# Latent attention on one NeuronCore: the rotated query part of two heads in one projection, its high and low parts stacked, and 1/rowsum at the residual add

## The chip, the cores and the metric

One core of a Trainium2 chip runs the whole program, one launch. The metric is the device time of that launch in microseconds, lower is better.

## What is computed

Four blocks in a row over x of 4 sequences of 512 tokens with 512 features, each block behind a layer norm and added to x: window attention, a ternary MLP, a multi-head latent attention, and a mixture of experts. The change is in the third. Cut to what matters:

```python
q = rmsnorm(h @ Wq_a, q_norm_w) @ Wq_b               # 384 -> 16 heads x (128 + 64)
q_pass, q_rot = q[..., :128], q[..., 128:]
kv = rmsnorm(h @ Wkv_a, kv_norm_w) @ Wkv_b           # 128 -> 16 heads x (128 + 128)
k_pass, v = kv[..., :128], kv[..., 128:]
k_rot = (h @ Wk_rope)[:, :, None, :]                 # one for all heads
q_rot, k_rot = apply_rope(q_rot, cos, sin), apply_rope(k_rot, cos, sin)
# apply_rope: concat([x1 * c - x2 * s, x2 * c + x1 * s])
scores = einsum(concat(q_pass, q_rot), concat(k_pass, k_rot)) / sqrt(192)
att = softmax(where(tril, scores, -inf));  y = (att @ v) @ Wo
```

## The kernel before

All matrix products are in float32 accuracy by a split: each operand has a high part (fp32r) and a low part (what is left), and `three` (L1593) issues three matmuls, high x high, high x low and low x high.

`latent_projections` leaves, for all 2048 tokens, the turned latents `lat_hi` and `lat_lo`: five slabs of 128 rows, three of the normed query latent, one of the normed key/value latent, and one of the rotated keys, which holds the 64 rotated key features twice. `make_latent` writes those two copies.

`latent_attention` goes through 64 steps, 16 heads by 4 sequences, the sequence fastest. Per head, Wq and Wk are combined (`make_wp`, at the end of the head before's second step) and Wv and Wo (`make_wvo`, at the end of its third). Each step of TensorE works on four steps of the pipeline at once, in this order:

- `scores` of the step before: for each of four query tiles (128 to 512 keys wide) three matmuls of q against the latent slab and three of z against the rope slab
- `turn`: ten transposes of the probabilities two steps back
- `outputs` three steps back: four tiles of 512 columns, twelve matmuls, into banks 6, 7, 0, 1
- `project` of this step: nine matmuls of 512 columns for q (bank 2), then nine for z (bank 6)
- `mix` two steps back: values by turned probabilities, twelve matmuls into bank 7

z holds the rope part: rows 0 to 63 are the raw rope features, rows 64 to 127 the same with the halves swapped (the weights hold them twice), and one VectorE multiplication with `rotate` (cosines above, sines below) makes `zf`; the sum of the two is left to the matmul, as the keys stand there twice. ScalarE then makes `z_hi`, VectorE `z_lo`.

VectorE's order in a step is: `o_lo`, the four masks with the row minimum (into `probs`), three `pt_lo`, the reciprocal of the row sums and four multiplications of the probabilities with it, four residual adds from PSUM into `x_res`, `zf`, `q_lo`, `z_lo`, and in some steps the splits of the next head's weights. ScalarE: `o_hi`, four exponentials with row sums, three `pt_hi`, `q_hi`, `z_hi`, and weights. SP loads each next head's weights, 768 KB, into one buffer, as soon as the one before has been split.

The first eight steps, the last eight and the three behind them are written out; a loop of eight steps stands between. Each engine has its own queue in the order written, and semaphores count what is done.

Of the kernel before, what the change touches and what calls it, by code (L numbers as in the profile page):

```python
# [20 lines left out]
P = 128  # L21
# [943 lines left out]
L_HEADS = 16  # L965
# [56 lines left out]
def latent_projections(nc, x_res, ident, lat_hi, lat_lo, v_hi, v_lo, wqa, wkr, norm_w, key_cos, key_sin,  # L1022
# [4 lines left out]
    with ExitStack() as ctx:  # L1027
# [167 lines left out]
        def _(dve):  # L1195
# [25 lines left out]
            def make_latent(t, par):  # L1221
# [8 lines left out]
                dve.wait_ge(rot_ready, 3 * t + 3)  # L1230
                for c in range(2):
                    o = Q_LORA + KV_LORA + ROPE * c
                    dve.tensor_tensor(latent[:, par, o:o + ROPE], rot[:, par, 0, :], rot[:, par, 1, :], ALU.add)\
                       .then_inc(latent_ready, 1)
# [83 lines left out]
def latent_attention(nc, x_res, ident, lat_hi, lat_lo, v_hi, v_lo, w_raw, head_w, causal, rotation):  # L1318
# [3 lines left out]
    with ExitStack() as ctx:  # L1322
# [8 lines left out]
        wr_hi = sb("d_wr_hi", [P, 2, KQ * P], F32R)  # L1331
        wr_lo = sb("d_wr_lo", [P, 2, KQ * P], F32R)
# [5 lines left out]
        rotate = sb("d_rotate", [P, SEQ])  # L1338
        q_hi = sb("d_q_hi", [P, 2, SEQ], F32R)
        q_lo = sb("d_q_lo", [P, 2, SEQ], F32R)  # L1340
        zf = sb("d_zf", [P, SEQ])
        z_hi = sb("d_z_hi", [P, 2, SEQ], F32R)
        z_lo = sb("d_z_lo", [P, 2, SEQ], F32R)
# [5 lines left out]
        rinv = sb("d_rinv", [P, 2, TPB])  # L1349
# [20 lines left out]
        q_lo_ready = sem("d_q_lo_ready")  # L1370
        zf_ready = sem("d_zf_ready")
        z_hi_ready = sem("d_z_hi_ready")
        z_lo_ready = sem("d_z_lo_ready")
        scores_ready = sem("d_scores_ready")
# [3 lines left out]
        probs_ready = sem("d_probs_ready")  # L1378
# [29 lines left out]

        def prepares(s, b):

            return s.b == b and begun(s) and not (isinstance(s.j, int) and s.off >= STEPS - BATCH)
# [3 lines left out]
        @block.sync  # L1415
        def _(sp):
            sp.dma_start(mask[:], causal).then_inc(tables_loaded, 16)
            sp.dma_start(rotate[:], rotation).then_inc(tables_loaded, 16)
            with sp.Fori(1, L_HEADS) as h:

                sp.wait_ge(keys_lo, h)
                sp.wait_ge(rope_lo, h)
                sp.wait_ge(values_lo, h)
                sp.dma_start(w_raw[:], head_w[bass.ds(h, 1)].rearrange("a p n -> p (a n)")).then_inc(w_loaded, 16)
            sp.wait_ge(w_loaded, 16 * (L_HEADS - 1))

        @block.scalar
        def _(act):
            def split_keys(h, slot, first=False):
# [4 lines left out]
                act.activation(wr_hi[:, slot, :], w_raw[:, H_WR:H_WV], ACT.Copy).then_inc(rope_hi, 1)  # L1434
# [20 lines left out]
            def step(s):  # L1455
# [22 lines left out]
                if begun(s):  # L1478
                    act.wait_ge(q_made, s.count(1, 1))
                    act.activation(q_hi[:, s.off % 2, :], psum[:, L_Q_BANK, :], ACT.Copy).then_inc(q_hi_ready, 1)  # L1480
                    act.wait_ge(zf_ready, s.count(1, 1))
                    act.activation(z_hi[:, s.off % 2, :], zf[:], ACT.Copy).then_inc(z_hi_ready, 1)
# [8 lines left out]
        def _(dve):  # L1491
            def split_keys(h, slot):
# [3 lines left out]
                dve.wait_ge(rope_hi, h.count(1, 1))  # L1496
                dve.tensor_tensor(wr_lo[:, slot, :], w_raw[:, H_WR:H_WV], wr_hi[:, slot, :].bitcast(F32),
                                  ALU.subtract).then_inc(rope_lo, 1)
# [21 lines left out]
            keep_wvo(h0, 0)  # L1520

            def step(s):
# [12 lines left out]
                if begun(n):  # L1535
# [3 lines left out]
                    for i in range(TPB):  # L1539
# [6 lines left out]
                           .then_inc(masked_ready, 1)  # L1546
                if begun(e):
# [4 lines left out]
                if begun(n):  # L1552
                    dve.wait_ge(exp_ready, n.count(TPB, TPB))
                    dve.reciprocal(rinv[:, n.off % 2, :], rowsum[:, n.off % 2, :]).then_inc(rinv_ready, 1)
                    dve.wait_ge(rinv_ready, n.count(1, 1))
                    for i in range(TPB):
                        c, w = SCORE_OFFSET[i], P * (i + 1)
                        part = probs[:, n.off % 2, c:c + w]
                        dve.tensor_scalar(part, part, rinv[:, n.off % 2, i:i + 1], None, ALU.mult)\
                           .then_inc(probs_ready, 1)  # L1560
                if begun(o):
                    for i, bank in enumerate(L_OUT_BANKS):
                        dve.wait_ge(out_ready, o.count(TPB, i + 1))

                        if started(o, BATCH):
                            dve.wait_ge(added, o.count(TPB, i + 1 - TPB * BATCH))
                        tile = x_res[:, o.b * TPB + i, :]
                        dve.tensor_tensor(tile, psum[:, bank, :], tile, ALU.add).then_inc(added, 1)  # L1568
                if begun(s):
                    dve.wait_ge(z_made, s.count(1, 1))  # L1570
                    if started(s, 1):
                        dve.wait_ge(z_hi_ready, s.count())
                        dve.wait_ge(z_lo_ready, s.count())
                    dve.tensor_tensor(zf[:], psum[:, L_Z_BANK, :], rotate[:], ALU.mult).then_inc(zf_ready, 1)
                    dve.wait_ge(q_hi_ready, s.count(1, 1))
                    dve.tensor_tensor(q_lo[:, s.off % 2, :], psum[:, L_Q_BANK, :], q_hi[:, s.off % 2, :].bitcast(F32),
                                      ALU.subtract).then_inc(q_lo_ready, 1)
                    dve.wait_ge(z_hi_ready, s.count(1, 1))
                    dve.tensor_tensor(z_lo[:, s.off % 2, :], zf[:], z_hi[:, s.off % 2, :].bitcast(F32),
# [922 lines left out]
```

## Time and profile before

| | |
|---|---|
| median of 3 runs | 2698.24 us (2697.94 to 2702.15) |
| the profiled execution, its own time | 2698.22 us |
| its span, first to last instruction | 2696.5 us |
| TensorE busy | 2340.3 us, 87% of the span |
| VectorE busy | 1510.3 us, 56% |
| ScalarE busy | 1057.0 us, 39% |
| mean granted TensorE clock | 0.95 of full |

The profile is of one execution. Busy time counts the instructions themselves, not waits. Matmuls overlap one another, so the duration of one is longer than the distance from its start to the next one's. The latent attention is about a third of the span.

### The profile page before, as it was taken

The numbers are of one execution on the slowest core, as the hardware profiler recorded it, in microseconds if no ns is written. First come the engines' busy times: TensorE is split into PE (matmuls) and PEld (weight loads), VectorE is DVE, ScalarE is ACT, GpSimd is POOL, SyncE is SP. The second block draws the span as 40 slices with busy tenths as digits, with TensorE's granted clock in tenths as the row PEclk, the third lists the DMA queues.
The fourth block names the chain that finished last, engine by engine and source line by source line (L and its number), as shares of the span: only waits on it lengthen the run. The fifth ranks groups of instructions, "written<-read, shape, count | busy, mean of one in ns | idle before, by whom it ended". The sixth has DMA issues, their size and how long they took to land. (4 is left out here: it accounts for less than half of the span.)

```text
span 2696.5 us, 41224 instructions
## 1 busy us (share of the span) xinstructions
PE 2340.3 (87%) x12766; PEld 1931.9 (72%) x12767; DVE 1510.3 (56%) x3375; ACT 1057.0 (39%) x2352; POOL 340.1 (13%) x462
## 2 busy tenths in 40 slices
PE   5787786599996699999999999999676999999996
PEld 4566564477775578888888888888465787787884
DVE  4544644767665557676767776776552323223335
ACT  3654744244434443434343434343521323223321
POOL 0100101434322200000000000000343000000024
PEclk8889889799998899999999999999888999999998
DMA  5242323200001000000000000000365313214136
GB/s 175 79 125 53 104 67 130 78 0 0 0 1 37 18 15 12 13 12 23 12 12 12 12 12 12 12 12 1 112 212 204 109 62 111 91 54 148 54 103 205
DMA packets 68736, 168.72 MB, mean 63 GB/s; under 512 B 7472, under 2 KB 23856, under 8 KB 65072
## 3 DMA queue, kind: packets, MB, share of 16 engines
q1 hardware_dynamic: 52544, 110.08, 13.1%
q0 software_dynamic: 16112, 57.68, 6.5%
q8 instruction: 37, 0.61, 0.1%
q14 instruction: 43, 0.35, 0.0%
HBM read 102.72 MB, written 49.28 MB: 56 GB/s over the span
## 5 line engine op out<-in xcount | busy, mean ns | idle before, releaser
L2275 PE MATMUL e_psum<-e_w_hi,e_xt_hi 128*128 (+1 forms) x560 | 227.7, 407 | 21.9 <-DVE e_xt_lo L2223 9.5
L2275 PE MATMUL e_psum<-e_w_hi,e_xt_lo 128*128 (+1 forms) x560 | 221.1, 395 | 0.0
L2275 PE MATMUL e_psum<-e_w_lo,e_xt_hi 128*128 (+1 forms) x560 | 220.8, 394 | 0.0
L1472 ACT ACTIVATE d_probs<-d_probs,d_low 128x128 f32<-128x128 f32 (+3 forms) x256 | 142.9, 559 | 165.4 <-DVE d_low L1543 165.4
L366 DVE CUSTOM_DVE_ANT_0 a_masked<-a_psum,a_mask 128x256 f32<-128x256 f32 (+3 forms) x256 | 114.7, 486 | 105.7 <-PE a_psum L478 98.8
L2251 DVE TENSOR_TENSOR e_product<-e_gated,e_psum 128x512 f32<-128x512 f32 x70 | 48.1, 686 | 222.7 <-PE e_psum L2275 219.3
L1543 DVE CUSTOM_DVE_ANT_0 d_probs<-d_psum,d_mask 128x128 f32<-128x128 f32 (+3 forms) x256 | 118.3, 490 | 95.9 <-PE d_psum L1593 91.6
L1568 DVE TENSOR_TENSOR x_res<-d_psum,x_res 128x512 f32<-128x512 f32 x256 | 158.7, 681 | 1.1 <-PE d_psum L1593 1.1
L490 PE MATMUL a_psum<-ident,a_probs 128*128 128x128 f32 x640 | 97.0, 308 | 64.9 <-DVE a_probs_t L381 41.4
L1550 DVE TENSOR_TENSOR d_pt_lo<-d_psum,d_pt_hi 128x512 fp32r<-128x512 f32 (+1 forms) x192 | 103.7, 595 | 86.9 <-ACT d_pt_hi L1477 86.9
L311 ACT ACTIVATE a_probs<-a_masked,a_low 128x256 f32<-128x256 f32 (+3 forms) x256 | 140.4, 561 | 8.6 <-DVE a_low L366 8.6
L2275 PEld LDWEIGHTS e_psum<-e_w_hi,e_xt_hi 128*128 128x128 f32 x560 | 106.9, 191 | 44.8 <-issue 14.1
L490 PEld LDWEIGHTS a_psum<-ident,a_probs 128*128 128x128 f32 x640 | 83.1, 159 | 77.8 <-ACT a_probs_t L287 49.3
L1964 POOL DMA_DIRECT2D e_raw<-d_weights_dram x3 | 2.6, 856 | 994.2 <-POOLq L68 994.2
L2260 DVE TENSOR_TENSOR e_ht_lo<-e_psum,e_ht_hi 128x512 fp32r<-128x512 f32 x70 | 48.4, 691 | 140.5 <-ACT e_ht_hi L2095 140.2
L2275 PEld LDWEIGHTS e_psum<-e_w_hi,e_xt_lo 128*128 128x128 f32 x560 | 106.5, 190 | 23.3
L2275 PEld LDWEIGHTS e_psum<-e_w_lo,e_xt_hi 128*128 128x128 f32 x560 | 107.0, 191 | 20.5
L2275 PE MATMUL e_psum<-e_w_hi,e_ht_hi 128*128 (+1 forms) x280 | 117.2, 419 | 3.3 <-issue 1.9
L2074 ACT ACTIVATE e_xt_hi<-e_psum 128x512 fp32r<-128x512 f32 x70 | 41.9, 599 | 192.3 <-PE e_psum L2323 192.1
L1480 ACT ACTIVATE d_q_hi<-d_psum 128x512 fp32r<-128x512 f32 x64 | 38.3, 598 | 196.5 <-PE d_psum L1593 196.5
L911 PE MATMUL b_psum<-b_tern_fc,b_xq_hi 128*128 128x512 f32 x256 | 103.5, 404 | 13.1 <-DVE b_xq_lo L811 13.1
L2275 PE MATMUL e_psum<-e_w_hi,e_ht_lo 128*128 (+1 forms) x280 | 111.2, 397 | 0.0
(310 smaller groups left out, 6656.0 us busy)
## 6 DMA issues: line engine op xcount, KB each, us to landing
e_raw<-d_weights_dram POOLq DMA_DIRECT2D x27, 1024.0 KB, 7.4
e_xs<-slot_in SPq DMA_DIRECT2D x70, 256.0 KB, 2.7
slot_out<-e_ys SPq DMA_DIRECT2D x54, 256.0 KB, 2.0
slot_in<-zeros SPq DMA_DIRECT2D x4, 3328.0 KB, 15.8
head_raw<-c_heads_dram SPq DMA_DIRECT2D x16, 768.0 KB, 4.4
a_q_stack<-a_qk_hi SPq DMA_DIRECT2D x32, 256.0 KB, 3.7
a_xn<-b_weights_dram SPq DMA_DIRECT2D x8, 1024.0 KB, 7.5
b_raw<-b_weights_dram SPq DMA_DIRECT2D x8, 1024.0 KB, 4.9
```

The lines of the kernel that those rows point to most:

```text
L311: act.activation(probs[:, s % 2, o:o + w], masked[:, s % 2, o:o + w], ACT.Exp, bias=low[:, s % 2, i:i + 1], scale=-1.0, accum_out=rowsum[: ...
L366: dve.tensor_tensor_reduce(masked[:, h % 2, o:o + w], psum[:, bank, c:c + w], mask[:, o:o + w], -(HS ** -0.5), -MASKED, ALU.add, ALU.min, ...
L490: ins = pe.transpose(psum[:, bank, c + P * (i - j):c + P * (i - j + 1)], probs[:, h % 2, o:o + P], ident[:])
L911: ins = pe.matmul(psum[:, s, :], part[:, par, k, :], tern[FC][:, k, 512 * s:512 * s + 512], start=k == 0 and part is xq_hi, stop=k == KD - ...
L1472: act.activation(part, part, ACT.Exp, bias=low[:, n.off % 2, i:i + 1], scale=-1.0, accum_out=rowsum[:, n.off % 2, i:i + 1]).then_inc(exp_r ...
L1543: dve.tensor_tensor_reduce(probs[:, n.off % 2, c:c + w], psum[:, bank, at:at + w], mask[:, SEQ - w:SEQ], -((NOPE + ROPE) ** -0.5), -MASKED ...
L1550: dve.tensor_tensor(pt_lo[:, c:c + w], psum[:, bank, 0:w], pt_hi[:, c:c + w].bitcast(F32), ALU.subtract).then_inc(pt_lo_ready, 1)
L1568: dve.tensor_tensor(tile, psum[:, bank, :], tile, ALU.add).then_inc(added, 1)
L2074: act.activation(xt_hi[:], chunks(X_BANK), ACT.Copy).then_inc(xt_hi_ready, 1)
L2251: dve.tensor_tensor(product[:], gated[:], psum[:, GATE_BANK, :], ALU.mult).then_inc(product_ready, 1)
L2260: dve.tensor_tensor(ht_lo[:], chunks(H_BANK), ht_hi[:].bitcast(F32), ALU.subtract)\
L2275: ins = pe.matmul(out, a, c, start=first and i == 0, stop=last and i == 2)
```

## The change

The rope part of two heads of the same sequence is now projected at once: the 128 rows of `wr` are the 64 rope features of an even head and the 64 of the next odd one, interleaved in 32s, and nine matmuls (`project_pair`) serve both. `for_pair` names the steps that have one: the four steps of an even head. Its z block is issued one step ahead (behind `project` of the step before; the first ahead of all steps). `turn_z` on VectorE, also a step ahead, does the whole rotation in four operations: the product with the cosines, two products of 64 rows each that read the other half's partitions with the sines, and the sum. ScalarE copies `zf` into two tiles, `z_even` and `z_odd`; VectorE makes `z_lo` for both heads; and four SBUF to SBUF transfers on SP (32 rows, 64 KB each) put the low rows over the other head's rows in each tile. Each tile then holds, for its head, 64 high and 64 low rows, so that against the doubled keys two matmuls, with `lat_hi` and `lat_lo`, stand for three. The key's layout follows (halves in blocks of 32).

The probabilities are no longer scaled: `turn` waits for the exponentials alone, and the residual add becomes one operation that multiplies with `rinv` and adds; `rinv` is kept for four steps. `q_hi`, `q_lo` and the rope weights go from two buffers to one, and the rope weights are split once for two heads. SP's loop of loads is written into the steps, behind the transfers of the same step.

```diff
-                    o = Q_LORA + KV_LORA + ROPE * c
-                    dve.tensor_tensor(latent[:, par, o:o + ROPE], rot[:, par, 0, :], rot[:, par, 1, :], ALU.add)\
+                    dve.tensor_tensor(keys[:, c], first, second, ALU.add).then_inc(latent_ready, 1)
...
+        def for_pair(m):
+            return 0 <= m.off % Step.SPAN < BATCH and begun(m) and not (isinstance(m.j, int) and m.off >= STEPS)
...
 sp:
+            def step(s):
+                if for_pair(s):
+                    slot = s.off % 2
+                    wait_apart(sp, z_lo_ready, pairs(s, 1, 1))
+                    for stack, at, rows in ((z_even[:, slot, :], 32, 0), (z_even[:, slot, :], 96, 64),
+                                            (z_odd[:, s.b, :], 0, 32), (z_odd[:, s.b, :], 64, 96)):
+                        sp.dma_start(stack[at:at + 32, :].bitcast(F32), z_lo[rows:rows + 32, :].bitcast(F32)).then_inc(z_moved, 16)
+                if s.b == 3 and begun(s) and not (isinstance(s.j, int) and s.off >= STEPS - 2 * BATCH):
+                    load(Step2(s.head.j, s.head.off + 2))
...
 act, between o_hi and the exponentials:
+                if for_pair(s):
+                    act.wait_ge(zf_ready, pairs(s, 1, 1))
+                    act.activation(z_even[:, s.off % 2, :], zf[:], ACT.Copy).then_inc(z_hi_ready, 1)
+                    act.activation(z_odd[:, s.b, :], zf[:], ACT.Copy).then_inc(z_hi_ready, 1)
...
 dve:
+            def turn_z(m):
+                half = P // 2
+                turned_part = z_lo[:].bitcast(F32)
+                first = isinstance(m.j, int) and m.off == 0
+                dve.wait_ge(z_made, pairs(m, 1, 1))
+                if not first:
+                    dve.wait_ge(z_hi_ready, pairs(m, 2))
+                    dve.wait_ge(z_lo_ready, pairs(m))
+                    dve.wait_ge(z_moved, pairs(m, 64))
+                dve.tensor_tensor(zf[:], psum[:, L_Z_BANK, :], rotate[:, 0, :], ALU.mult).then_inc(z_turned, 1)
+                dve.tensor_tensor(turned_part[0:half, :], psum[half:P, L_Z_BANK, :], rotate[0:half, 1, :], ALU.mult)\
+                   .then_inc(z_turned, 1)
+                dve.tensor_tensor(turned_part[half:P, :], psum[0:half, L_Z_BANK, :], rotate[half:P, 1, :], ALU.mult)\
+                   .then_inc(z_turned, 1)
+                dve.wait_ge(z_turned, pairs(m, 3, 3))
+                dve.tensor_tensor(zf[:], zf[:], turned_part, ALU.add).then_inc(zf_ready, 1)
...
 dve, between the masks and pt_lo:
+                if for_pair(s):
+                    dve.wait_ge(z_hi_ready, pairs(s, 2, 2))
+                    dve.tensor_tensor(z_lo[:], zf[:], z_even[:, s.off % 2, :].bitcast(F32), ALU.subtract)\
+                       .then_inc(z_lo_ready, 1)
...
 dve, the row sums and the residual add:
-                        dve.tensor_scalar(part, part, rinv[:, n.off % 2, i:i + 1], None, ALU.mult)\
-                           .then_inc(probs_ready, 1)
-                        dve.tensor_tensor(tile, psum[:, bank, :], tile, ALU.add).then_inc(added, 1)
+                        dve.scalar_tensor_tensor(out=tile, in0=psum[:, bank, :], scalar=rinv[:, o.off % BATCH, i:i + 1],
+                                                 in1=tile, op0=ALU.mult, op1=ALU.add).then_inc(added, 1)
...
 dve, at the end of the step, behind q_lo (zf and z_lo of each step are gone there):
+                if for_pair(s.back(-1)):
+                    turn_z(s.back(-1))
...
 pe, scores:
-                pe.wait_ge(z_lo_ready, n.count(1, 1))
+                if for_pair(n):
+                    pe.wait_ge(z_moved, pairs(n, 64, 64))
+                stack = z_even[:, n.off % 2, :] if n.off // BATCH % 2 == 0 else z_odd[:, n.b, :]
-                    three(out, z_hi[:, n.off % 2, rows], z_lo[:, n.off % 2, rows], lat_hi[:, KQ + 1, ks],
-                          lat_lo[:, KQ + 1, ks], False, True).then_inc(scores_ready, 1)
+                    pe.matmul(out, stack[:, rows], lat_hi[:, KQ + 1, ks], start=False, stop=False)
+                    pe.matmul(out, stack[:, rows], lat_lo[:, KQ + 1, ks], start=False, stop=True)\
+                      .then_inc(scores_ready, 1)
...
 pe, step:
                 if begun(o):
+                    if for_pair(s):
+                        pe.wait_ge(z_turned, pairs(s, 3, 3))
                     outputs(o)
                 if begun(s):
                     project(s)
+                m = s.back(-1)
+                if for_pair(m):
+                    if m.b == 0:
+                        pe.wait_ge(rope_lo, pair_of(m.head, 1))
+                    if started(s, 3):
+                        pe.wait_ge(added, s.count(TPB, 1 - 3 * TPB))
+                    elif m.off > 0:
+                        pe.wait_ge(z_turned, pairs(s, 3, 3))
+                    project_pair(m)
                 if begun(e):
                     mix(e)
```

## Rows read from the trace of the kernel before

**Rows 1.** Busy time by engine in 1320 to 1440 us, granted clock, DMA share, GB/s.

```profile
1320.00:1440.00 120.00, 116.13 (x633) 99.33 (x633) 85.02 (x202) 48.57 (x122) 0.00 (x0) 1.00 0.04 13
```

**Rows 2.** Waits in 960 to 1900 us: us in total, times, longest.

```profile
PE d_psum L1593 <- DVE d_pre_lo L1507: 16.2, 15, 1.1
...
PE d_psum L1593 <- issue: 7.6, 21, 0.4
PE d_psum L1593 <- DVE d_z_lo L1579: 7.3, 13, 1.3
```

**Rows 3.** TensorE's timeline: start and duration in us, operation, idle time before.

```profile
1290.33 0.32 PE L1593 MATMUL d_psum<-lat_hi,d_q_hi 128*128 128x128 f32 x1 [0.50 <-DVE d_z_lo L1579]
...
1410.46 0.32 PE L1593 MATMUL d_psum<-lat_hi,d_q_hi 128*128 128x128 f32 x1 [0.50 <-DVE d_z_lo L1579]
...
1411.07 0.27 PE L1593 MATMUL d_psum<-lat_hi,d_z_lo 128*128 128x128 f32 x1
1411.18 0.33 PE L1593 MATMUL d_psum<-lat_hi,d_q_hi 128*128 128x256 f32 x1
...
1412.82 0.33 PE L1593 MATMUL d_psum<-lat_hi,d_z_lo 128*128 128x384 f32 x1
1412.99 0.39 PE L1593 MATMUL d_psum<-lat_hi,d_q_hi 128*128 128x512 f32 x1
...
1414.38 1.25 PE L1637 MATMUL d_psum<-ident,d_probs 128*128 128x128 f32 x10
1415.52 0.49 PE L1593 MATMUL d_psum<-d_wvo_hi,d_o_hi 128*128 128x512 f32 x1
...
1420.47 0.45 PE L1593 MATMUL d_psum<-lat_hi,d_wr_hi 128*128 128x512 f32 x1
...
1422.59 0.39 PE L1671 MATMUL d_psum<-d_pt_hi,v_hi 128*128 128x512 f32 x1
...
1424.34 0.27 PE L1671 MATMUL d_psum<-d_pt_hi,v_lo 128*128 128x128 f32 x1
1425.11 0.32 PE L1593 MATMUL d_psum<-lat_hi,d_q_hi 128*128 128x128 f32 x1 [0.50 <-DVE d_z_lo L1579]
```

**Rows 4.** VectorE's timeline in the step that starts at 1410.46 us.

```profile
1413.30 0.29 DVE L1543 CUSTOM_DVE_ANT_0 d_probs<-d_psum,d_mask 128x128 f32<-128x128 f32 x1 [1.98 <-PE d_psum L1593]
...
1414.68 0.69 DVE L1543 CUSTOM_DVE_ANT_0 d_probs<-d_psum,d_mask 128x512 f32<-128x512 f32 x1 [0.20 <-PE d_psum L1593]
...
1416.75 1.62 DVE L1550 TENSOR_TENSOR d_pt_lo<-d_psum,d_pt_hi 128x512 fp32r<-128x512 f32 x3 [1.37 <-ACT d_pt_hi L1477]
...
1418.49 1.27 DVE L1559 TENSOR_SCALAR d_probs<-d_probs,d_rinv 128x128 f32<-128x128 f32 x4
1419.68 2.47 DVE L1568 TENSOR_TENSOR x_res<-d_psum,x_res 128x512 f32<-128x512 f32 x4
...
1424.18 0.69 DVE L1579 TENSOR_TENSOR d_z_lo<-d_zf,d_z_hi 128x512 fp32r<-128x512 f32 x1
```

**Rows 5.** Groups of instructions by line and shape: count, busy us, mean ns.

```profile
L1482 ACT ACTIVATE d_z_hi<-d_zf 128x512 fp32r<-128x512 f32 x64 | 40.4, 632 | 146.6 <-DVE d_zf L1574 146.6
...
L2242 DVE SCALAR_TENSOR_TENSOR x_res<-e_rows,e_share_now,x_res 128x512 f32 x36 | 27.1, 753 | 12.0 <-DMA e_rows<-slot_out,e_result_row 10.4 <-DVE e_share_now L2235 0.8
```

**Rows 6.** DMA issues: KB each, median us to landing.

```profile
a_k_stack<-a_qk_lo SPq DMA_DIRECT2D x16, 64.0 KB, 2.0
```

**Rows 7.** SP's timeline at the start of the latent attention.

```profile
931.39 0.42 SPq L1418 DMA_DIRECT2D d_rotate<-c_rotation_dram  x1
```

**Rows 8.** TensorE's timeline at the stage's start and end.

```profile
949.44 0.30 PE L1593 MATMUL d_psum<-lat_hi,d_q_hi 128*128 128x128 f32 x1 [2.26 <-DVE d_z_lo L1579]
...
950.92 0.52 PE L1593 MATMUL d_psum<-lat_hi,d_q_hi 128*128 128x384 f32 x1
...
962.59 0.30 PE L1593 MATMUL d_psum<-lat_hi,d_q_hi 128*128 128x128 f32 x1 [1.31 <-DVE d_z_lo L1579]
...
1899.17 0.47 PE L1671 MATMUL d_psum<-d_pt_hi,v_hi 128*128 128x512 f32 x1 [2.59 <-DVE x_res L1568]
```

More of the change, by code:

```diff
@@ L1370, in latent_attention @@
         q_lo_ready = sem("d_q_lo_ready")
+        z_turned = sem("d_z_turned")
         zf_ready = sem("d_zf_ready")
@@ L1407, in started, with pairs, pair_of @@
             return not isinstance(s.j, int) or s.off >= n
+        def for_pair(m):
+            return 0 <= m.off % Step.SPAN < BATCH and begun(m) and not (isinstance(m.j, int) and m.off >= STEPS)
+        def pairs(m, each=1, more=0):
+            n = (m.off // Step.SPAN * BATCH + m.off % Step.SPAN) * each + more
+            return n if isinstance(m.j, int) else m.j * (BATCH * each) + n
+        def pair_of(h, more=0):
+            n = h.off // 2 + more
+            return n if isinstance(h.j, int) else h.j + n
         def prepares(s, b):
@@ L1417, in _, with load @@
             sp.dma_start(mask[:], causal).then_inc(tables_loaded, 16)
[L1418 to L1424, printed above, removed]
+            sp.dma_start(rotate[:], rotation.rearrange("(a p) n -> p a n", a=2)).then_inc(tables_loaded, 16)
+            def load(h):
+                wait_apart(sp, keys_lo, h.count())
+                if h.off % 2 == 1:
+                    wait_apart(sp, rope_lo, pair_of(h, 1))
+                wait_apart(sp, values_lo, h.count())
+                at = h.off if isinstance(h.j, int) else h.j * 2 + h.off
+                sp.dma_start(w_raw[:], head_w[bass.ds(at, 1)].rearrange("a p n -> p (a n)")).then_inc(w_loaded, 16)
+            def step(s):
[7 more added lines that the diff above has]
+                    load(Step2(s.head.j, s.head.off + 2))
+            load(Step2(0, 1))
+            run(sp, step)
             sp.wait_ge(w_loaded, 16 * (L_HEADS - 1))
+            sp.wait_ge(z_moved, 64 * BATCH * (L_HEADS // 2))
         @block.scalar
@@ L1553, in step @@
                     dve.wait_ge(exp_ready, n.count(TPB, TPB))
[L1554 to L1558, printed above, removed]
-                        dve.tensor_scalar(part, part, rinv[:, n.off % 2, i:i + 1], None, ALU.mult)\
-                           .then_inc(probs_ready, 1)
+                    if started(n, BATCH):
+                        dve.wait_ge(added, n.count(TPB, TPB - TPB * BATCH))
+                    dve.reciprocal(rinv[:, n.off % BATCH, :], rowsum[:, n.off % 2, :]).then_inc(rinv_ready, 1)
                 if begun(o):
@@ L1651, in project, with project_pair @@
                 toks = slice(s.b * SEQ, s.b * SEQ + SEQ)
-                for bank, hi, lo, made in ((L_Q_BANK, wp_hi, wp_lo, q_made), (L_Z_BANK, wr_hi, wr_lo, z_made)):
-                    if bank == L_Z_BANK and started(s, 3):
-                        pe.wait_ge(added, s.count(TPB, 1 - 3 * TPB))
-                    for k in range(KQ):
-                        ins = three(psum[:, bank, :], hi[:, slot, P * k:P * k + P], lo[:, slot, P * k:P * k + P],
-                                    lat_hi[:, k, toks], lat_lo[:, k, toks], k == 0, k == KQ - 1)
-                    ins.then_inc(made, 1)
+                for k in range(KQ):
+                    ins = three(psum[:, L_Q_BANK, :], wp_hi[:, slot, P * k:P * k + P], wp_lo[:, slot, P * k:P * k + P],
+                                lat_hi[:, k, toks], lat_lo[:, k, toks], k == 0, k == KQ - 1)
+                ins.then_inc(q_made, 1)
+            def project_pair(m):
+                toks = slice(m.b * SEQ, m.b * SEQ + SEQ)
+                for k in range(KQ):
+                    ins = three(psum[:, L_Z_BANK, :], wr_hi[:, P * k:P * k + P], wr_lo[:, P * k:P * k + P],
+                                lat_hi[:, k, toks], lat_lo[:, k, toks], k == 0, k == KQ - 1)
+                ins.then_inc(z_made, 1)
+            pe.wait_ge(rope_lo, 1)
+            project_pair(Step(0, 0))
             def mix(e):
@@ L2455, in head_weights @@
     half = NOPE + ROPE // 2
-    wr = np.concatenate([wq[:, :, NOPE:], wq[:, :, half:], wq[:, :, NOPE:half]], axis=2)
-    wr = wr.reshape(KQ, P, L_HEADS, P).transpose(2, 1, 0, 3).reshape(L_HEADS, P, KQ * P)
+    parts = (wq[:, :, NOPE:half], wq[:, :, half:])
+    wr = np.stack([part[:, c::2] for part in parts for c in range(2)], axis=2)
+    wr = wr.reshape(KQ, P, L_HEADS // 2, P).transpose(2, 1, 0, 3).reshape(L_HEADS // 2, P, KQ * P).repeat(2, axis=0)
     return np.concatenate([wq[:, :, :NOPE].transpose(1, 2, 0), wkv[:, :, :NOPE].transpose(1, 2, 0), wr,
```

59 lines of the change are left out of this document (27 added, 32 removed).

## The prediction

> **What bounds the kernel now.** I read the page first (the shares are in the table above): TensorE is by far the busiest engine. Then busy time by stretches, to see the stage that the change touches by itself: between 1320 and 1440 us TensorE is busy 116.13 of 120 us at a granted clock of 1.00, VectorE 85.02, ScalarE 48.57 [rows 1]. So in this stage (64 steps) what leaves TensorE's queue shortens the time, as long as nothing else becomes the pace. Then the waits, for what is left of TensorE's idle time: the scores wait for z_lo (21 waits of about 0.36 us that the view puts down to issue, 12 of about 0.5, and one of 1.3), and the combining of Wv and Wo waits 15 times, 1.08 us each, for the low part of the raw values [rows 2]. Then the timeline of TensorE through one period and one step: the first score matmuls of two heads' distance start at 1290.33 and 1410.46, a period of 120.13 us for 8 steps; scores, transposes, outputs, q block, z block and mixing follow in that order [rows 3]. Last VectorE in the same step, to see how far behind it runs [rows 4].
>
> **What leaves TensorE.** Matmuls overlap, so I price by distances between starts and not by the durations shown. The third rope matmul goes in each of four score tiles: from the last z_lo matmul to the next tile is 0.11 us at 128 columns and 0.17 at 384; at 256 I take 0.12, between them; at 512 the z block's pace, (1422.59 - 1420.47) / 9 = 0.24 [rows 3]. Together 0.64 us a step. The z block of nine matmuls takes 2.12 us [rows 3] and is now made for half of the steps. I call a step whose TensorE queue holds a z block heavy (the last step of an odd head, the first three of an even one), the others light.
>
> **What then sets a light step.** From the first score matmul, TensorE needs (1414.38 - 1410.46) - 0.64 = 3.28 us for scores, 1.14 for transposes, 4.95 for outputs and q block (1415.52 to 1420.47), 1.86 for mixing (1422.59 to 1424.34 and 0.11 for the last): 11.23 us [rows 3]. The rival chain is VectorE's: the last mask now starts 4.22 - 0.64 = 3.58 after the first score matmul, the pt_lo copies at 6.29 - 0.64 = 5.65, and the residual adds, in the place of the four probability scalings that are gone (1418.49 to 1419.68, 1.19 us), at 8.03 - 0.64 = 7.39 [rows 3, 4]. The add becomes a scalar_tensor_tensor. The 128x512 row of that operation is 753 ns [rows 5], against 681 ns for one add (2.47 us for four, 0.62 apart [rows 4]); that is 0.07 more each at most, 0 at least, and I take 0.07. Four end near 10.1, q_lo at 10.75, and with the 0.24 that TensorE took to start after z_lo (1424.87 to 1425.11 [rows 3, 4]) the next scores may start at 11.0. So TensorE stays the pace in a light step by some 0.2 us, and the wait for z_lo disappears from it.
>
> The Trainium skill says otherwise of this operation: DVE (Vector Engine) Microarchitecture Reference, Points that are easy to get wrong, says that this instruction with two SBUF sources that aren't bf16 has half the throughput. The row with two f32 sources in SBUF is that of 753 ns, so the trace doesn't bear the halving out [rows 5]; by the page the sum would be that of the second rival below.
>
> **What sets a heavy step.** TensorE needs 11.23 + 2.12 = 13.35, and q_lo at 11.0 is early. VectorE now does four operations of turn_z when the z block ends (11.5 us after the first score matmul): I take 0.62 us each as for 128x512, 2.6 us with their waits, so they end 0.9 us into the next step. No row has an operation that reads 64 partitions and writes 64 others; its price lies between one and two passes, and I take one, since the two halves are plain products of 512 columns. o_lo (0.7) follows, and the first mask, at 2.84 before [rows 4], is due only at 2.4, three tiles of the scores being 0.4 shorter. ScalarE's two copies, 632 ns each [rows 5], are done before the first exponential at 2.7. The new z_lo subtraction falls after the last mask (4.3) and before pt_lo (5.65), where VectorE sat idle 1.37 us [rows 4]. So these are hidden at no price; without that cover z_lo would put 0.6 us on each heavy step.
>
> **The transfers.** z_lo is ready at 5.0; four moves of 64 KB follow on SP. The nearest row lands 64 KB from SBUF to SBUF in 2.0 us [rows 6], and SP needs up to 0.42 us for one issue [rows 7], so 4 x 0.42 + 2.0 = 3.7 us if they overlap, 8.0 in series; I take 3.7, as each issue is a row of its own and none waits for a landing. They land at 8.7. The scores that need them start at 13.35, and the next turn_z, which waits for them too since it writes z_lo, at 11.7. Behind the moves on SP stands only the next head's weights, needed over 15 us later.
>
> **The combining of Wv and Wo.** It waits for VectorE's split of the values, which stands behind q_lo in an odd head and behind turn_z in an even one. Odd: q_lo ends at 10.75, the split 0.75 later, against mixing's end at 11.25, so 0.25 us instead of 1.08. Even: turn_z ends at 14.3, the split at 15.1, mixing at 13.4: 1.7 us. That is 7 x -0.8 + 8 x 0.65 = -0.4 us.
>
> **Start and end.** The first scores started at 949.44, 2.26 us after TensorE fell idle [rows 8]. Now the z block goes ahead of the q block (-2.1), but three more VectorE operations (1.9), one more copy (0.6) and the moves (3.7) stand in the chain; the first scores come 4.4 us later, the second z block fits into that wait, and so the second scores come about 2.4 us later than 962.59 (between 0 and 6). That takes in the doubled rotation table, some 0.3 us. At the end mixing waited 2.59 us for the adds [rows 8], behind the four scalings: -1.2 + 0.4 for the dearer adds, and -0.6 for the last scores, -1.3 with rounding.
>
> **The sum.** From the second scores to the last: 62 steps x 0.64 = 39.7; z blocks 62 less 29 that remain, 33 x 2.12 = 70.0; waits for z_lo 7.6 + 7.3 less the 1.3 counted at the start = 13.6 [rows 2]; 0.4. That is -123.7, +2.4 at the start, -1.3 at the end: -122.6 us. The profiled execution took 2698.22 us (1.7 more than its span of 2696.5), the median 2698.24, so both give 2576 us. The edits in the key's layout, the halved split of the rope weights and the single q buffers cost nothing: they issue as many or fewer operations in places where the engine isn't the pace.
>
> **Rivals.**
> 1. TensorE's clock falls. It stood at 1.00 with waits of 1.08 in it [rows 1, 2]; after 2.26 us idle the matmuls from 950.92 took 0.52 instead of 0.33 for 384 columns [rows 8], the lower level of 1.2 GHz. The new wait of 1.7 us lies between. If it falls each time, the scores behind it take 0.52 / 0.33 times their 3.28 us, 1.9 more, 8 x 1.9 = 15: 2591 us. The skill's TensorE: Matmul & The Clock Gate, A second HAM failure mode, has short idle times between groups of matmuls make the clock swing; the rows show none at waits of up to 1.1 us.
> 2. scalar_tensor_tensor at half rate. Adds would be 1.22 us apart, q_lo 2.1 us later: light steps wait 1.9 x 33 = 63 us, and turn_z starts 1.3 late in heavy ones, which makes the masks and so the outputs about 0.6 late, 32 x 0.6 = 19: 2658 us. Against it stands the 753 ns row.
> 3. The crossing halves cost two passes. turn_z ends 1.4 later: masks 0.6 late in 32 steps (19) and the split 8 x 1.4 = 11: 2606 us.
> 4. Slower than before: the moves become the pace of the even heads. From z_lo to the next z_lo runs landing + turn_z 2.6 + o_lo 0.7 + masks 2.2 + z_lo 0.7 + wakes 0.3, landing + 6.5 us. Up to a landing of 6.9 us this is hidden under 13.35; with the four in series (8.0) it costs 1.1 x 32 = 36, 2611 us; from 10.7 us on it eats the whole gain, and at 12 us a step is 5.1 longer, 32 x 5.1 = 165: 2739 us. The 2.0 us row speaks against it; that the moves share the queue with the weights of the next head speaks for it.
>
> **Chances.** Forecast (2566 to 2586) 0.68; clock 0.10; half rate 0.05; crossing halves 0.07; moves in series but still faster 0.05; moves slower than 10.7 us, 0.03, and a further 0.02 for a landing where gain and loss cancel. The range runs from 2561, where the waits for the split that I kept (7 x 0.25 + 8 x 1.7 = 15 us) go as well, to 2609, which takes in the clock and the crossing halves. A measurement of this kernel tells about 0.2%, 5 us, from no change: faster 0.95, same 0.02, slower 0.03.
>
> **What would show it.** After: 8 steps in about 104.7 us, light steps near 11.2 and heavy ones near 13.4 in turns of four; about 288 matmuls fewer with wr and 256 fewer with z; no wait of scores for z_lo or for the moves; waits for the raw values' low part of two lengths, 0.2 and 1.7. Wrong would be scores or turn_z waiting on a transfer, the 128x512 add above 0.8 us, a half product above 0.75 us, or a granted clock under 1.00 within the stage.

## The result and the profile after

The changed kernel took 2607.09 us (median of 4 runs, 2603.15 to 2611.12), the kernel before 2698.09 beside it: ratio 0.9662, 95% interval 0.9638 to 0.9685, faster by 91 us. The forecast was 2576, a gain of 122 us: the direction held and the time lies in the range of 2561 to 2609, but 21 us above the upper end that the likeliest case was given (2586). A quarter of the forecast gain is missing.

The steps first, by the start of the first score matmul of each in TensorE's timeline of the changed kernel:

```profile
1333.10 0.27 PE L1647 MATMUL d_psum<-lat_hi,d_q_hi 128*128 128x128 f32 x1
1345.24 0.28 PE L1647 MATMUL d_psum<-lat_hi,d_q_hi 128*128 128x128 f32 x1
1357.59 0.22 PE L1647 MATMUL d_psum<-lat_hi,d_q_hi 128*128 128x128 f32 x1
1370.66 0.27 PE L1647 MATMUL d_psum<-lat_hi,d_q_hi 128*128 128x128 f32 x1
1388.82 0.27 PE L1647 MATMUL d_psum<-lat_hi,d_q_hi 128*128 128x128 f32 x1
1403.20 0.28 PE L1647 MATMUL d_psum<-lat_hi,d_q_hi 128*128 128x128 f32 x1
1419.37 0.22 PE L1647 MATMUL d_psum<-lat_hi,d_q_hi 128*128 128x128 f32 x1
1432.12 0.27 PE L1647 MATMUL d_psum<-lat_hi,d_q_hi 128*128 128x128 f32 x1
1443.25 0.27 PE L1647 MATMUL d_psum<-lat_hi,d_q_hi 128*128 128x128 f32 x1
```

The distances are 12.14, 12.35, 13.07, **18.16**, 14.38, 16.17, **12.75**, 11.13; the first two light steps hold the next head's key and value work besides, as do the two from 1388.82 on. A clean light step has 11.13 (forecast 11.23), a clean heavy one 13.07 (forecast 13.35), and no score matmul here waits for q_lo or for a move, where [rows 3] had 0.50. Two numbers stand out, and both repeat: the step in which the 8-step loop turns took 18.12, 19.43, 18.16, 19.54 and 16.75 us at five turns, and the light step behind the last heavy one of an even head took 12.57 to 12.75 instead of 11.16 in 7 of 8 cases.

The waits of 960 to 1780 us show what is new (us in total, times, longest):

```profile
PE d_psum L1647 <- DVE d_low L1600: 18.6, 7, 3.7
PE d_psum L1647 <- DVE d_pre_lo L1544: 17.5, 15, 1.9
...
DVE d_o_lo L1590 <- issue: 12.3, 5, 2.6
DVE d_probs L1600 <- issue: 11.8, 10, 1.7
```

The 15 waits for the raw values' low part are there, now of two lengths, as forecast (0.32 and 1.92 against 0.25 and 1.7). Of the first line, five waits of 3.3 to 3.7 us are the matmuls of the outputs, which wait for the masks. The last two lines say why: VectorE stood still, five times ahead of o_lo, with nothing that the profile can name. Its timeline at one turn:

```profile
1259.92 0.69 DVE L1575 TENSOR_TENSOR d_zf<-d_zf,d_z_lo 128x512 f32<-128x512 f32 x1
1263.19 0.69 DVE L1590 TENSOR_TENSOR d_o_lo<-d_psum,d_o_hi 128x512 fp32r<-128x512 f32 x1 [2.58 <-issue]
1263.80 0.28 DVE L1600 CUSTOM_DVE_ANT_0 d_probs<-d_psum,d_mask 128x128 f32<-128x128 f32 x1
...
1265.77 0.43 DVE L1600 CUSTOM_DVE_ANT_0 d_probs<-d_psum,d_mask 128x256 f32<-128x256 f32 x1 [1.68 <-issue]
```

turn_z ended at 1260.61, o_lo could have followed, and came 2.58 us later; between the first and the second mask 1.68 more went. TensorE, behind it:

```profile
1267.52 0.79 PE L1647 MATMUL d_psum<-d_wvo_hi,d_o_hi 128*128 128x512 f32 x1 [3.69 <-DVE d_low L1600]
1268.11 0.63 PE L1647 MATMUL d_psum<-d_wvo_lo,d_o_hi 128*128 128x512 f32 x1
```

and, in windows of 7.5 us behind two of these waits (busy time by engine, then the granted clock):

```profile
1267.50:1275.00 7.50, 7.48 (x22) 5.97 (x23) 4.90 (x9) 1.89 (x5) 0.00 (x0) 0.65 0.14 35
1598.80:1606.30 7.50, 7.48 (x33) 6.15 (x34) 5.50 (x11) 3.01 (x7) 0.00 (x0) 1.00 0.14 35
```

Behind the wait of 3.69 us the mean clock is 0.65, with 22 matmuls in the time of 33; behind the one of 3.40 (the 16.75 step) it stayed at 1.00. A step at the turn without any of this takes 13.31 us (experiment 1). So a turn costs the wait, 3.3 to 3.7 us, and up to 2.6 for the clock (19.54 - 13.31 - 3.65).

What moved in VectorE's idle time shows in the page's list of DMA queues (packets, MB, share). Before, and then after:

```profile
q14 instruction: 43, 0.35, 0.0%
```

```profile
q14 instruction: 68, 0.56, 0.1%
```

25 packets of 8 KB more. The same list for the loop alone has none of q14 before (1160 to 1780 us) and 25 after (1150 to 1680), five for each of five turns: three at the turn itself, the other two 37 to 40 and 84 to 86 us behind it, where VectorE has no such hole. In the turn above the three fall within 1255 to 1268 us; the row cuts that stretch into 40 slices of 0.325 us, and each has what all DMA moved:

```profile
GB/s 0 0 0 0 0 0 0 0 0 0 0 0 0 0 0 0 0 0 0 25 0 0 0 0 0 0 25 0 0 0 0 0 0 0 25 0 0 0 0 0
...
q14 instruction: 3, 0.02, 0.7%
```

The first two lie in the slices from 1261.2 and 1263.5 us; o_lo and the second mask follow about 2 us behind them, at 1263.19 and 1265.77.

The second loss: a wait of 1.92 us that ended at 1418.57, and the view by windows behind it:

```profile
1418.57 0.50 PE L1647 MATMUL d_psum<-d_pre_hi 128*128 128x512 f32 x1 [1.92 <-DVE d_pre_lo L1544]
...
1418.60:1419.30 0.70, 0.70 (x3) 0.62 (x4) 0.00 (x0) 0.00 (x0) 0.00 (x0) 1.00 0.00 0
1419.40:1422.80 3.40, 3.40 (x16) 3.40 (x15) 1.29 (x2) 2.12 (x4) 0.00 (x0) 0.51 0.00 0
1422.80:1432.00 9.20, 9.20 (x49) 7.74 (x48) 7.46 (x18) 4.21 (x12) 0.00 (x0) 1.00 0.37 113
```

In the 3.4 us of the middle row the clock is at 0.51, the lower of its two levels, 1.2 of 2.4 GHz. The prices of the changed operations, from groups by shape and from the DMA issues:

```profile
L1627 DVE SCALAR_TENSOR_TENSOR x_res<-d_psum,d_rinv,x_res 128x512 f32<-128x512 f32 x236 | 159.5, 738 | 1.4 <-PE d_psum L1647 1.4
...
L1570 DVE TENSOR_TENSOR d_z_lo<-d_psum,d_rotate 64x512 f32<-64x512 f32 x30 | 20.8, 693 | 0.9
```

```profile
d_z_even<-d_z_lo SPq DMA_DIRECT2D x64, 64.0 KB, 2.0
d_z_odd<-d_z_lo SPq DMA_DIRECT2D x64, 64.0 KB, 2.0
d_rotate<-c_rotation_dram SPq DMA_DIRECT2D x1, 512.0 KB, 5.3
```

The add is 0.74 us, not 1.22, and a product that reads 64 partitions and writes the 64 others takes 0.69, as long as one over 128. The moves land in 2.0 us. At the stage's start:

```profile
956.96 0.45 PE L1647 MATMUL d_psum<-lat_hi,d_q_hi 128*128 128x128 f32 x1 [4.37 <-DMA d_z_odd<-d_z_lo]
...
968.80 0.28 PE L1647 MATMUL d_psum<-lat_hi,d_q_hi 128*128 128x128 f32 x1
```

**Where the time went.** Ahead of the stage the changed kernel ran 0.9 us later. The second scores came 5.3 us later than before beyond that (968.80 - 962.59 - 0.9; forecast 2.4). From there to the last scores 831.3 us passed instead of 926.0, -94.6 (forecast -123.7). From the last scores to the stage's end (taken as the next stage's first VectorE operation, at 1917.52 and 1826.44) -2.7 (forecast -1.3). Behind that +3.3. That makes -87.8, the difference of the two spans, 2696.5 and 2608.7.

### The profile page after: what moved, and what is told of

It reads as the page before. It is cut to its first block and busy times, and to the rows that moved or that the text cites. A ratio compares the mean times of both kernels' runs of the same rounds, so it can differ in the third digit from the quotient of the medians.

```text
span 2608.7 us, 40258 instructions
## 1 busy us (share of the span) xinstructions
PE 2242.7 (86%) x12222; PEld 1859.3 (71%) x12223; DVE 1461.7 (56%) x3143; ACT 1047.3 (40%) x2344; POOL 340.8 (13%) x462
## 5 line engine op out<-in xcount | busy, mean ns | idle before, releaser
L1627 DVE SCALAR_TENSOR_TENSOR x_res<-d_psum,d_rinv,x_res 128x512 f32<-128x512 f32 x256 | 173.2, 738 | 2.4 <-PE d_psum L1647 2.4
L1647 PE MATMUL d_psum<-d_wvo_hi,d_o_hi 128*128 128x512 f32 x256 | 110.5, 432 | 19.5 <-DVE d_low L1600 17.7
```

What stands on the lines that cost most here:

```text
L1627: dve.scalar_tensor_tensor(out=tile, in0=psum[:, bank, :], scalar=rinv[:, o.off % BATCH, i:i + 1], in1=tile, op0=ALU.mult, op1=ALU.add).th ...
L1647: ins = pe.matmul(out, a, c, start=first and i == 0, stop=last and i == 2)
```

## Experiments

Theory P: VectorE's loop body now lies so among its instructions that each turn of the loop fetches some of them again, and the holes are those fetches. Theory C: the split of the values, which stands behind turn_z in an even head, makes the 1.92 us waits and with them the slower clock.

**1. Another place for the loop.**

```diff
+            for i in range(24):
+                dve.tensor_tensor(filler[:, i:i + 1], ident[:, i:i + 1], ident[:, i:i + 1], ALU.add)
             h0 = Step2(0, 0)
```

> The changed kernel with 24 tiny VectorE additions (one column into a tile that nothing reads) ahead of the stage's first split, where VectorE waits about 7 us for a table anyway. They only move VectorE's loop of eight steps further along its instruction stream. Theory P (place of the loop): the two holes of 2.58 and 1.68 us in VectorE's work at five of the loop's turns are instruction fetches, five packets of 8 KB a turn where the kernel before has none within its loop, because the loop of 341 instructions now lies over one more 8 KB piece of the stream than before. Moved by 24 instructions it lies over one less: the fetches in the loop and both holes go, the five steps of 16.8 to 19.5 us come down to about 13.2, and the time falls by 25 us from 2607 to about 2582. Rival T (work at the turn): the holes come from what the step does, turn_z ahead of the loop's turn or the moves beside it; then nothing changes, 2607.

Measured: 2579.66 us, ratio 0.9534 (0.9518 to 0.955). The five turns took 13.31 or 13.32 us, and q14 has 43 packets again, the count of before. The same turn of VectorE as above has no hole:

```profile
1251.00 0.69 DVE L1578 TENSOR_TENSOR d_zf<-d_zf,d_z_lo 128x512 f32<-128x512 f32 x1
1251.61 0.68 DVE L1593 TENSOR_TENSOR d_o_lo<-d_psum,d_o_hi 128x512 fp32r<-128x512 f32 x1
1252.81 0.29 DVE L1603 CUSTOM_DVE_ANT_0 d_probs<-d_psum,d_mask 128x128 f32<-128x128 f32 x1 [0.52 <-PE d_psum L1687]
...
1253.08 0.42 DVE L1603 CUSTOM_DVE_ANT_0 d_probs<-d_psum,d_mask 128x256 f32<-128x256 f32 x1
```

o_lo follows turn_z at once, and the masks wait for TensorE again. With twenty-four operations more, 801.4 us pass from the second scores to the last instead of 831.3: the holes came from the place, not from the work. The changed kernel itself was not run on this chip. By its two ratios elsewhere, 0.9662 and 0.9609 (7 below), the gain in whole time is 20 to 35 us, where theory P had 25.

**2. The split of the values ahead of turn_z.**

```diff
+                if prepares(s, 2):
+                    split_values(nxt)
                 if for_pair(s.back(-1)):
                     turn_z(s.back(-1))
                 if prepares(s, 0):
                     split_keys(nxt, slot)
-                if prepares(s, 2):
-                    split_values(nxt)
```

> The changed kernel with VectorE's split of the values ahead of turn_z instead of behind it, so that the combining of Wv and Wo does not wait for turn_z in the even heads. Theory C (wait and clock): the eight waits of 1.92 us become about 0.3, and with them goes the lower clock in the step behind them (12.6 us instead of 11.1 in seven of eight): 8 x 1.6 + 7 x 1.5 = 23, about 2584 us. Rival: the clock falls there for another reason, then only the wait goes, 13 us, 2594; or turn_z, 0.7 us later, makes the masks of the next step late and takes back 0.5 us in each of eight steps, 2588.

Measured: 2582.75 us, ratio 0.9546 (0.953 to 0.9561). The 1.92 us waits are gone, their step takes 14.02 instead of 16.2, the one behind it 11.21 instead of 12.7; the turns keep their 18.2 to 19.5. So the slower clock followed from the wait: with the wait gone it is gone in all eight of these steps.

**3. The kernel before, its loop shifted by 45 such additions.**

```diff
+            for i in range(45):
+                dve.tensor_tensor(filler[:, i:i + 1], ident[:, i:i + 1], ident[:, i:i + 1], ALU.add)
             h0 = Step2(0, 0)
```

> The kernel before with 45 of the same tiny VectorE additions at the same place, so that its own loop of 348 instructions lies over one more 8 KB piece. Theory P: fetches appear at five of the loop's turns, with holes of about 2.6 and 1.7 us in VectorE's work; VectorE sat idle about 2 us before its masks there, so the masks and with them TensorE are late by 2 to 4.5 us, clock included: slower by 10 to 22 us, about 2714. Rival T: the kernel before has neither turn_z nor moves, so there are no holes and the time stays within 2 us of 2698.

Measured: 2705.5 us, ratio 0.9993 (0.9981 to 1.0006), no difference. The time is what rival T had, and the price that I expected was wrong. But the fetches of theory P came: q14 has 68 packets, five a turn, and the hole ahead of o_lo is there, without turn_z or moves in the kernel. The one between the masks is not.

```profile
1168.34 0.69 DVE L1582 TENSOR_TENSOR d_z_lo<-d_zf,d_z_hi 128x512 fp32r<-128x512 f32 x1
1171.46 0.69 DVE L1536 TENSOR_TENSOR d_o_lo<-d_psum,d_o_hi 128x512 fp32r<-128x512 f32 x1 [2.43 <-issue]
1172.11 0.29 DVE L1546 CUSTOM_DVE_ANT_0 d_probs<-d_psum,d_mask 128x128 f32<-128x128 f32 x1
```

Unshifted, the same place reads:

```profile
1170.43 0.69 DVE L1533 TENSOR_TENSOR d_o_lo<-d_psum,d_o_hi 128x512 fp32r<-128x512 f32 x1 [0.40 <-ACT d_o_hi L1466]
1173.10 0.29 DVE L1543 CUSTOM_DVE_ANT_0 d_probs<-d_psum,d_mask 128x128 f32<-128x128 f32 x1 [1.98 <-PE d_psum L1593]
```

There VectorE waited 0.40 us for o_hi and 1.98 for the scores anyway, 2.38 together, and the hole of 2.43 disappears in them. In the changed kernel turn_z has filled most of that idle time, and the masks come late.

**4. 1/rowsum at the residual add alone**, in the kernel before (with 25 additions, so that the loop isn't fetched again).

```diff
-                    for i in range(TPB):
-                        c, w = SCORE_OFFSET[i], P * (i + 1)
-                        part = probs[:, n.off % 2, c:c + w]
-                        dve.tensor_scalar(part, part, rinv[:, n.off % 2, i:i + 1], None, ALU.mult)\
-                           .then_inc(probs_ready, 1)
...
-                        dve.tensor_tensor(tile, psum[:, bank, :], tile, ALU.add).then_inc(added, 1)
+                        dve.scalar_tensor_tensor(out=tile, in0=psum[:, bank, :], scalar=rinv[:, o.off % BATCH, i:i + 1],
+                                                 in1=tile, op0=ALU.mult, op1=ALU.add).then_inc(added, 1)
...
-                pe.wait_ge(probs_ready, e.count(TPB, TPB))
+                pe.wait_ge(exp_ready, e.count(TPB, TPB))
```

> The kernel before with only the change of 1/rowsum (no scaling of the probabilities, the residual add scales), and 25 tiny VectorE additions to keep its loop clear of the fetches that theory P supposes. If TensorE is the pace in the kernel before and its waits for z_lo hang on the z block alone, this part by itself gives 1 to 4 us, at the stage's end: about 2695. Rival: VectorE's queue sets these waits, or the turning of the probabilities waits for the scaling; then 0.4 us in half of the steps and more, 2685 or less.

Measured: 2690.86 us, ratio 0.9942 (0.9925 to 0.9958), 16 us. That is the size that the rival had (13 us or more), not its place: most steps are 0.1 to 0.2 us shorter (14.42 to 14.23, 14.50 to 14.34), not half of them 0.4. In the traces 916.6 us pass from the second scores to the last instead of 926.0, so 9 of the 16 us are seen there; where the rest lies stays open. The waits of the kernel before in this stage have a line that I had passed over, and that is gone here:

```profile
PEld d_psum L1593 <- DVE x_res L1568: 15.4, 61, 0.3
```

The weight load of the z block waited 0.25 us for the residual adds in nearly every step, and the z block took 2.12 to 2.2 us. Without the scalings the adds come earlier, and it takes 2.04.

**5. The stacked rotated part alone**: the changed kernel with the scalings kept on VectorE, and the residual add a plain one again.

```diff
+                    for i in range(TPB):
+                        c, w = SCORE_OFFSET[i], P * (i + 1)
+                        part = probs[:, n.off % 2, c:c + w]
+                        dve.tensor_scalar(part, part, rinv[:, n.off % BATCH, i:i + 1], None, ALU.mult)\
+                           .then_inc(probs_ready, 1)
...
-                pe.wait_ge(exp_ready, e.count(TPB, TPB))
+                pe.wait_ge(probs_ready, e.count(TPB, TPB))
```

> The changed kernel, but the probabilities are scaled by 1/rowsum on VectorE as before, the transposes wait for that, and the residual add is a plain add again; the stacked rotated part stays. Theory A (VectorE's freed time is what lets a light step run at TensorE's pace): between the pt_lo copies and the adds stand 1.19 us of scalings again, the four adds are 0.28 cheaper, so q_lo comes 0.9 later, at 11.65 behind the first score matmul; with 0.24 until TensorE starts, light steps go from 11.13 to about 11.9, heavy ones stay near 13.1. Some 30 light steps x 0.77 = 23 us: about 2630, with waits of the scores for q_lo in every light step. Rival B (the scalings were covered anyway, all the gain of the steps is TensorE's own matmuls): light steps stay at 11.13 and the time near 2607. The loop body is 28 instructions longer, so the long steps at the loop's turn may come out otherwise than in the changed kernel (anything from 0 to 25 us less); the light steps tell the theories apart, not the sum alone.

Measured: 2620.86 us, ratio 0.9689 (0.9663 to 0.9714), against 2600.41 for the changed kernel on the same chip (7 below). Clean light steps took 11.85 instead of 11.13, as theory A had it, but TensorE doesn't wait for q_lo: the mixing waits for the adds.

```profile
1437.66 2.48 DVE L1632 TENSOR_TENSOR x_res<-d_psum,x_res 128x512 f32<-128x512 f32 x4
...
1439.00 0.50 PE L1738 MATMUL d_psum<-d_pt_hi,v_hi 128*128 128x512 f32 x1 [0.48 <-DVE x_res L1632]
```

Its turns have the hole ahead of o_lo but not the one between the masks, and took 15.1 us at four of five. By whole times the two halves of the change nearly add up: by itself 1/rowsum is worth 16 us (experiment 4), the stack 84 (2705.01 - 2620.86), both together 105. Shorter turns help this sum: five take 77 us here and 92 in 7 below. The light steps show what is lost without 1/rowsum: 0.7 us each, as the shorter matmul work runs into VectorE.

**6. Both mendings**, the diffs of 1 and 2 together.

> The changed kernel with both mendings: 24 tiny additions ahead of the loop, and the split of the values ahead of turn_z. Theory A (two separate losses: long steps at the loop's turn, and waits of 1.92 us with the slower clock behind them): the gains add up, 27.5 + 24.4 = 52 us below the changed kernel, 2555 us, ratio to the kernel before 0.946; no step above 14.4, no wait above 0.7 us for the raw values' low part, a granted clock of 1.00 in all of the loop. Rival B (part of one loss hides in the other, as when the late outputs of a long step would have waited for the split anyway): 2560 to 2575, ratio 0.948 to 0.953.

Measured: 2555.11 us, ratio 0.9444 (0.9417 to 0.9471), 45.3 us below the changed kernel on the same chip. Theory A's time and ratio came out, but not its difference of 52, as the changed kernel itself takes 2600 us here. The traces decide: from the second scores to the last 776.5 us pass, in the changed kernel there 827.8, which is 51.3 more. The first mending took 801.4, the second 805.1, so they gain 26.4 and 22.7 against 827.8, 49.1 together: the losses add up. The window of [rows 1]:

```profile
1320.00:1440.00 120.00, 119.37 (x663) 103.81 (x663) 92.67 (x206) 56.57 (x147) 0.00 (x0) 1.00 0.09 28
```

TensorE is busy 99.5% of it, at a clock of 1.00; in the changed kernel it was 114.48 at 0.97. This version beats both kernels.

**7. The changed kernel again**, on the chip of experiments 5 and 6.

> The changed kernel itself, unaltered, beside the other two on one chip. Theory A (the long steps at the loop's turn come from where the loop lies among VectorE's instructions, which is fixed in the program): about 2607 us, ratio 0.966, and again five turns of 16.7 to 19.5 us with a VectorE idle of some 2.6 us ahead of o_lo in each. Rival B (they come of chance in one execution): other turns are long, or fewer of them, and the time scatters by more than 0.3%.

Measured: 2600.41 us (2598.53 to 2602.83), ratio 0.9609 (0.9583 to 0.9636). Again five long turns, 19.52, 16.64, 19.41, 16.89 and 19.17 us: which of them fall to the slower clock varies, that they are long doesn't. The ratio is 0.005 off the first one, more than the two intervals allow for, so kernels are compared within one chip.

**8. How many additions.** The diff of 1 with other counts, first 60:

```diff
-            for i in range(24):
+            for i in range(60):
```

> The changed kernel with 60 tiny VectorE additions ahead of the loop instead of the 24 that took the long steps away. Theory A (what decides is where the loop's 341 VectorE instructions lie against the pieces of 128 in which they are fetched: over three pieces none is fetched again, over four the turn fetches): with 60 the loop lies over four again, so the holes ahead of o_lo and between the masks come back, turns of 16.6 to 19.5 us instead of 13.3, five packets of the instruction queue in each turn, 2605 us, ratio 0.963. Rival B (any work ahead of the loop that delays VectorE a little, or that makes its program longer, takes the holes away): no hole, steps of 13.3, 2580 us, ratio 0.954.

and with 152 (all of these read the same column of `ident`):

> The changed kernel with 152 tiny additions ahead of the loop, 24 and one piece of 128 more. Theory A (place against pieces of 128): the same place as with 24, so no hole and no packet of the instruction queue inside the loop, turns of 13.3 us; 2580 us, ratio 0.954, plus at most 9 us if the additions (some 0.06 us each) are not covered at the start. Rival B (the threshold is a distance from the program's start, not a period of 128): the holes are there, 2605 us or more.

Measured: with 60, 2584.94 us, ratio 0.9587 (0.9561 to 0.9612); with 152, 2579.71, 0.9575 (0.9551 to 0.96). In the traces the fetches are where theory A has them: 68 packets and the hole with 60, none at a turn with 152 and turns of 13.30 to 13.32. With 0, 24, 60 and 152 additions the fetches are there, gone, there and gone, and 24 and 152 differ by 128. But the price I had for 60 was wrong: turns of 15.0 to 15.3, since the hole between the masks is gone and the one ahead of o_lo stands alone.

```profile
1249.93 0.69 DVE L1578 TENSOR_TENSOR d_zf<-d_zf,d_z_lo 128x512 f32<-128x512 f32 x1
1252.93 0.69 DVE L1593 TENSOR_TENSOR d_o_lo<-d_psum,d_o_hi 128x512 fp32r<-128x512 f32 x1 [2.31 <-issue]
```

By whole times the 60 and the 152 can't be told apart; the steps tell them apart.

## Why the prediction was right in direction and too high in gain

- **TensorE's own work: held.** 12222 matmuls against 12766, 544 fewer, the forecast 288 + 256. Light 11.13 against 11.23, heavy 13.07 against 13.35. The difference is in single terms that I copied from one step; in the heavy one that starts at 1357.59 the parts begin at

```profile
1360.77 1.25 PE L1693 MATMUL d_psum<-ident,d_probs 128*128 128x128 f32 x10
1361.83 0.50 PE L1647 MATMUL d_psum<-d_wvo_hi,d_o_hi 128*128 128x512 f32 x1
...
1366.76 0.39 PE L1647 MATMUL d_psum<-lat_hi,d_wr_hi 128*128 128x512 f32 x1
...
1368.80 0.39 PE L1734 MATMUL d_psum<-d_pt_hi,v_hi 128*128 128x512 f32 x1
```

  so the scores took 3.18 (forecast 3.28), the transposes 1.06 (1.14), outputs and q block 4.93 (4.95), the z block 2.04 (2.12). The copied step was one of the few of before with transposes of 1.14, most have 1.06; and its z block held the wait of its weight load for the adds (experiment 4). Clean steps came out 0.15 us shorter than forecast on average; over 62 steps that is 9 us to the good. That is net of some 0.2 us by which, in the loop, the outputs of an even head's steps start late (24 waits that the view calls issue, 5.1 us in experiment 1); they lie where the change added a wait for z_turned, which no run tests.
- **VectorE's prices: held for the add, a little low for turn_z.** The 738 ns add excludes the half rate for this operation, whose second source is PSUM (for two sources in SBUF the 753 ns of [rows 5] stand alone), and 693 ns exclude the two passes. But the operations of turn_z start 0.72 us apart and not 0.62 (1257.75, 1258.48, 1259.20 and 1259.92 in the turn shown above), so it took 2.86 us for 2.6. In the light step VectorE was ready ahead of TensorE. Experiment 5 shows how close: 0.9 us more of VectorE work costs 0.7 a step.
- **The moves: held in the loop** (2.0 us to landing, no wait), nearly held at the start: z_lo ended at 952.84 and the first scores began at 956.96, 4.1 us and not 3.7. The start as a whole was too cheap, 5.3 us later and not 2.4. The doubled table landed 1.2 us later (forecast 0.3), and the z block, which now stands first, ran at a granted clock of 0.50: 3.84 us for its nine matmuls, from 943.99 to 947.83, where 2.12 was the price.
- **The step that failed: "So these are hidden at no price".** turn_z was priced against the masks' due time and fitted, with 2.4 - 0.9 - 0.7 = 0.8 us to spare; where nothing was fetched, 0.52 were left (the wait of the first mask in experiment 1). I did not ask what else used VectorE's idle time. Where the loop turns, fetches of instructions cost VectorE 2.3 to 2.6 us ahead of o_lo and 1.5 to 1.7 behind the first mask, and turn_z had taken their cover: five turns cost 92.0 - 5 x 13.31 = 25.4 us. Experiments 1, 3 and 8 show both halves, the fetches and the cover. Where the changed loop would lie no row of before could say; that a fetch could fall there without cover could have been a rival.
- **The first rival came true beside the forecast, not instead of it.** The even heads' wait was 1.92 (1.7 forecast), and the clock fell behind it in 7 of 8 cases, 1.5 us each (1.9 forecast), 10.4 us. I gave it 0.10. It rested on waits of 1.08 that left the clock alone [rows 2] and 2.26 that did not [rows 8], and 1.92 lies nearer to the latter. A granted clock under 1.00 in the stage, which the prediction names as a sign of being wrong, came with both losses: 0.97 in the window of [rows 1]. The 2561 end of the range, with these waits gone, had the right cause: experiment 2.

Together, between the second scores and the last: 25.4 + 10.4 + 2.3 for the longer waits, less some 9 for the shorter steps, make 29 us, the distance from -123.7 to -94.6. That 2607 still lies inside the range is luck: the upper end of 2609 was made for the clock and the crossing halves, and the largest loss, the fetches, wasn't in it. Without the fetches alone (experiment 1) the ratio is 0.9534, 2572 us on the chip of before; that this is near 2576 comes in part from errors that cancel, the 9 us of shorter steps against the clock and the longer waits.

## What to carry to other kernels

Idle time of an engine that isn't the pace may be holding something that the profile calls issue: before work is put there, look for instruction packets at the loop's turn, and for their holes. When a shorter stage leaves one engine nearly full, put on the second engine first what the full one waits for next (the split ahead of turn_z took 25 us out of the steps, 801.4 to 776.5, at no cost). And a wait of a nearly full TensorE is priced with the lower clock that may follow: here 1.5 us on top of 1.92.

## What the runs showed of the hardware

- **A loop can fetch its instructions at each turn, by where it lies.** The loop's VectorE body has 341 instructions in the changed program, 348 before, so it didn't get longer. Fetched were five packets of 8 KB for each turn with 0 and 60 additions ahead of it and none with 24 and 152; a period of 128 instructions fits all four. That q14 is VectorE's queue is read from the same runs: additions on VectorE alone move its packets, and 128 more of them add one (44 with 152, 43 with 24). Why only two of the five packets leave a hole, and with 60 additions one, stays open. The Trainium skill, Runtime: NRT & Kernel Launch, Instruction fetch mechanics, says that an engine's sequencer fetches by its own DMA queue in blocks, and that a taken branch whose target isn't in the window held has to wait for a fetch; the holes behind the branch agree. The blocks there are 16 KiB, the packets of this queue 8 KB, and for this kernel the measured size counts.
- **The clock after a wait isn't certain.** After the waits of 1.8 to 1.9 us for the raw values' low part it fell in 7 of 8 cases in the first profile of the changed kernel, in 5 of 8 in those of experiments 1, 7 and 8 with 152, in 4 of 8 with 60, in 3 of 8 in experiment 5. After 3.3 to 3.7 us it fell in 4 of 5 in the first profile and in 3 of 5 in experiment 7. After the waits of 1.08 us of the kernel before it never fell: its granted clock is 1.00 from 960 to 1900 us.
- **A product over 64 partitions, from one half to the other, took as long as one over 128**: 693 and 692 ns. The operation behind it started 0.72 us after its start, behind plain adds over 128 partitions it is 0.62.
